# A new order of max pieces, weighings and projections in the first phase of an attention and feed-forward kernel

## What was changed

The same operations are issued in another order on three engines; `T_AT`, the place of the transposition of the next head's maxima among the pieces, goes from 6 to 4. The number of pieces behind an operation is given with it (`then`).

```diff
--- before.py
+++ after.py
@@ -76,7 +76,7 @@
 SLOTS = 2 * len(PIECES) + 1
 
 
-T_AT = 6
+T_AT = 4
 AHEAD = 2 * SLOTS - 1
 
 
@@ -710,43 +710,54 @@
                         piece(g + 2, k, slot + slot_of(k))
                     count += n
 
-                def next_scores(kb, beside):
+                def next_scores(kb, i, then):
                     follow = (g, kb) if kb < 8 else (g + 1, 0)
-                    for i in range(2):
-                        if follow[0] < ALL:
-                            scores(follow[0], follow[1], i)
-                        pieces(beside[i])
-
-                def weigh(kb, beside):
-                    for n in range(len(halves(kb))):
-                        values(g, kb, n)
-                        pieces(beside[n])
-
-                def unit(e):
-                    for part_of in range(2):
-                        extra(g, e, part_of)
-                        pieces(1)
-
-                next_scores(1, (1, 1))
-                weigh(0, (1, 1))
+                    if follow[0] < ALL:
+                        scores(follow[0], follow[1], i)
+                    pieces(then)
+
+                def weigh(kb, n, then):
+                    values(g, kb, n)
+                    pieces(then)
+
+                def unit(e, part_of, then):
+                    extra(g, e, part_of)
+                    pieces(then)
+
+                next_scores(1, 0, 1)
+                next_scores(1, 1, 1)
+                weigh(0, 0, 1)
+                next_scores(2, 0, 1)
+                weigh(0, 1, 1)
                 if g == ALL - 2:
                     max_transpose(g + 1, slot)
-                next_scores(2, (1, 1))
-                weigh(1, (0, 1))
-                next_scores(3, (1, 1))
-                weigh(2, (0, 1))
-                next_scores(4, (1, 1))
-                unit(0)
-                weigh(3, (0, 1))
-                next_scores(5, (0, 1))
-                unit(1)
-                next_scores(6, (0, 1))
-                weigh(4, (0,))
-                weigh(5, (1,))
-                next_scores(7, (0, 2))
-                next_scores(8, (1, 1))
-                weigh(6, (0,))
-                weigh(7, (0,))
+                next_scores(2, 1, 1)
+                weigh(1, 0, 2)
+                weigh(1, 1, 0)
+                next_scores(3, 0, 1)
+                next_scores(3, 1, 1)
+                weigh(2, 0, 0)
+                weigh(2, 1, 1)
+                next_scores(4, 0, 0)
+                weigh(3, 0, 1)
+                weigh(3, 1, 1)
+                next_scores(4, 1, 1)
+                unit(0, 0, 0)
+                unit(0, 1, 1)
+                next_scores(5, 0, 1)
+                next_scores(5, 1, 0)
+                unit(1, 0, 1)
+                unit(1, 1, 0)
+                next_scores(6, 0, 0)
+                next_scores(6, 1, 1)
+                weigh(4, 0, 1)
+                weigh(5, 0, 0)
+                next_scores(7, 0, 0)
+                next_scores(7, 1, 2)
+                next_scores(8, 0, 1)
+                next_scores(8, 1, 1)
+                weigh(6, 0, 1)
+                weigh(7, 0, 0)
 
             b = nb - 1
             pe.wait_ge(exp_done, done(ALL * 16))
@@ -1234,22 +1245,25 @@
 
             for g in range(ALL):
                 b, h = divmod(g, HEADS)
-                for kb in range(8):
-                    exps(g, kb)
-                    if kb == 0 and g:
-                        copy_out(g - 1, 1)
-                    if kb == 1 and g:
-                        invert(g - 1)
-                        if h % 4 == 1 and g > 4:
-                            over_time(g // 4 - 1)
-                    if kb == 4:
-                        extra_first(g, 0)
-                    if kb == 5:
-                        extra_second(g, 0)
-                        extra_first(g, 1)
-                    if kb == 6:
-                        copy_out(g, 0)
-                        extra_second(g, 1)
+                exps(g, 0)
+                if g:
+                    copy_out(g - 1, 1)
+                exps(g, 1)
+                if g:
+                    invert(g - 1)
+                    if h % 4 == 1 and g > 4:
+                        over_time(g // 4 - 1)
+                exps(g, 2)
+                exps(g, 3)
+                exps(g, 4)
+                extra_first(g, 0)
+                exps(g, 5)
+                extra_second(g, 0)
+                extra_first(g, 1)
+                exps(g, 6)
+                copy_out(g, 0)
+                exps(g, 7)
+                extra_second(g, 1)
             copy_out(ALL - 1, 1)
             invert(ALL - 1)
             over_time(nb * 4 - 1)
@@ -1616,23 +1630,25 @@
                     for k in range(24):
                         if k == T_AT:
                             copy_maxima(g + 1, slot + k)
-                        if k == T_AT + 1 and g:
+                        if k == 8 and g:
                             normalise(g - 1)
                         piece(g + 2, k, slot + slot_of(k))
-                        if k == 9 and h % 4 == 1 and g > 4:
+                        if k == 11 and h % 4 == 1 and g > 4:
                             over_time(g // 4 - 1)
-                        if k == 13:
+                        if k == 15:
                             extra(g, 0)
                         if k == 17:
                             extra(g, 1)
                         if h % 4 == 0 and g:
-                            if k == 15:
+                            if k == 13:
                                 sum_group(g // 4 - 1)
-                            if 20 <= k <= 21:
-                                half_statistics(g // 4 - 1, k - 20)
-                            if k == 23:
+                            if k == 14:
+                                half_statistics(g // 4 - 1, 0)
+                            if k == 16:
+                                half_statistics(g // 4 - 1, 1)
+                            if k == 18:
                                 statistics(g // 4 - 1)
-                        if h == 4 and b and k == 21:
+                        if h == 4 and b and k == 17:
                             divide(b - 1, 0)
                         if h == 5 and b and k == 3:
                             divide(b - 1, 1)
```

## What the kernel has to compute

```python
att1 = jnp.einsum('bhqd,bhkd->bhqk', q1, k1) * scale     # q1, k1: head size 16
att2 = jnp.einsum('bhqd,bhkd->bhqk', q2, k2) * scale
att1 = jax.nn.softmax(jnp.where(mask, att1, neg), axis=-1)  # mask: causal
att2 = jax.nn.softmax(jnp.where(mask, att2, neg), axis=-1)
att = att1 - lam[None] * att2
y = jnp.einsum('bhqk,bhkd->bhqd', att, v)                # v: head size 32
...
yn = ((yr - mean) * jax.lax.rsqrt(var + EPS)).reshape(b, H, t, NC)   # over time
out = jnp.einsum('btf,of->bto', y2, Wc)
```

## The kernel as it stood

| | before |
|---|---|
| time, median of 3 | 6137.9 us (6137.58 to 6144.04) |
| profiled execution, its own time | 6143.95 us |
| its span | 6141.9 us |
| PE busy | 5830.0 us (95%) |
| PEld busy | 2637.5 us (43%) |
| DVE busy | 4145.9 us (68%) |
| ACT busy | 3460.2 us (56%) |
| POOL busy | 910.1 us (15%) |

### Its profile

The page is one execution under the profiler, slowest core; times in us unless marked ns, Lnnn a source line. Parts: engine busy times, 40 slices in busy tenths (PEclk is TensorE's granted clock), DMA queues, the critical chain, the costliest instruction groups (busy, mean ns, idle before and its releaser), DMA issues.

```text
span 6141.9 us, 146596 instructions
## 1 busy us (share of the span) xinstructions
PE 5830.0 (95%) x58112; PEld 2637.5 (43%) x58112; DVE 4145.9 (68%) x10780; ACT 3460.2 (56%) x6980; POOL 910.1 (15%) x1873
## 2 busy tenths in 40 slices
PE   8999999999999999998699999999999999999985
PEld 3343434344343434433344444444444444444432
DVE  5777777777777777775566666666666666666633
ACT  4666666666666666665355555555555555555532
POOL 2222222222222222211000000000000000000000
PEclk9999999999999999999799999999999999999997
DMA  3333333332323333231100000000000000000004
GB/s 67 52 52 61 52 61 51 57 57 49 66 51 62 51 56 57 48 60 33 64 8 14 15 8 14 14 8 15 12 27 15 11 11 15 11 11 15 11 28 144
DMA packets 137129, 232.17 MB, mean 38 GB/s; under 512 B 40476, under 2 KB 40604, under 8 KB 135680
## 3 DMA queue, kind: packets, MB, share of 16 engines
q1 hardware_dynamic: 136448, 222.83, 17.5%
HBM read 53.86 MB, written 33.55 MB: 14 GB/s over the span
## 4 chain that ended last, share of the span: by engine, by line
PE 81%; issue 6%; DVE 6%; ACT 4%; DMA 2%; POOL 1%; SPq 0%; POOLq 0%; ACTq 0%; DVEq 0%
PE ps L548 21%; PE ps L677 14%; PE ps L769 12%; PE ps L908 5%; PE ps L938 5%; PE ps L925 5%; PE ps L835 5%; PE ps L855 4%; PE ps L843 4%; ACT pt L1179 3%; DVE mc L1542 2%; PE ps L875 2%; PE ps L813 1%; PE ps L822 1%; DVE junk L1538 1%
## 5 line engine op out<-in xcount | busy, mean ns | idle before, releaser
L1179 ACT ACTIVATE pt<-ps 128x1024 f32<-128x1024 f32 (+7 forms) x2048 | 1235.7, 652 | 747.5 <-PE ps L548 525.5
L1538 DVE CUSTOM_DVE_ANT_0 junk<-ps,causal 128x128 bf16<-128x128 f32 (+3 forms) x2048 | 989.2, 487 | 439.7 <-PE ps L548 422.7
L548 PE MATMUL ps<-kt,qt 96*32 96x512 bf16 (+3 forms) x12288 | 1066.9, 332 | 100.0 <-DVE mc L1542 55.8
L677 PE MATMUL ps<-pt,ones 128*32 128x512 f32 (+3 forms) x6144 | 1151.1, 489 | 0.0
L677 PE MATMUL ps<-pt,vs 128*32 128x512 f32 (+3 forms) x3072 | 1147.6, 489 | 0.0
L677 PE MATMUL ps<-pt,va 128*32 128x512 f32 (+3 forms) x3072 | 1144.2, 487 | 0.5 <-POOL pt L1952 0.4
L548 PE MATMUL ps<-qt,kt 98*32 98x512 bf16 (+3 forms) x12288 | 827.9, 328 | 42.0 <-ACT pt L1179 32.7
L769 PE MATMUL ps<-wqkv,xs 128*128 128x512 f32 x1536 | 786.1, 621 | 13.8 <-DMA wqkv<-in_wqkv 13.8
L1542 DVE TENSOR_REDUCE mc<-ps 128x1 f32<-128x512 f32 x1024 | 704.8, 688 | 99.7 <-PE ps L548 77.0
L1952 POOL TENSOR_SCALAR_AFFINE_SELECT pt<-pt 128x256 f32<-128x256 f32 x1024 | 454.9, 444 | 2139.2 <-ACT pt L1179 2139.2
L548 PEld LDWEIGHTS ps<-kt,qt 96*32 96x32 bf16 x12288 | 347.9, 94 | 893.9 <-DVE mc L1538 429.4
(11 more groups left out here) (147 smaller groups left out, 8570.0 us busy)
## 6 DMA issues: line engine op xcount, KB each, us to landing
qt<-part SPq DMA_DIRECT2D x768, 64.0 KB, 2.4
kt<-part SPq DMA_DIRECT2D x768, 64.0 KB, 2.5
ya<-wy SPq DMA_DIRECT2D x128, 128.0 KB, 2.3
yb<-wy SPq DMA_DIRECT2D x128, 128.0 KB, 2.3
xs<-between_phases SPq DMA_DIRECT2D x32, 512.0 KB, 3.9
between_phases<-xo SPq DMA_DIRECT2D x32, 512.0 KB, 2.8
xt<-in_x SPq DMA_DIRECT2D x16, 512.0 KB, 6.0
between_phases<-z SPq DMA_DIRECT2D x16, 512.0 KB, 2.8
```

The source lines that it names most:

```text
L548: mmi = pe.matmul(ps[32 * q:32 * q + 32, bank, lo:hi], weights[:, 32 * q:32 * q + 32], moving, start=start, stop=stop)
L677: mmi = pe.matmul(ps[32 * q:32 * q + 32, 4 + half, lo - half * 512:hi - half * 512], w, probs(kb)[:, i, lo - first(kb):hi - first(kb)], st ...
L1179: act.activation(probs(kb)[:, i, kb * P - first(kb):1024 - first(kb)], ps[:, 2 * i:2 * i + 2, :].rearrange("p a q -> p (a q)")[:, kb * P:1 ...
L1538: ins = dve.tensor_tensor_reduce(out=junk[:, bank - 6, 0:w], in0=ps[:, bank, 0:w], in1=causal[:, 512 - w:512], scale=1.0, scalar=NEG, op0= ...
```

## Expected

The prediction took TensorE, with gaps, to bound the first phase. Gains of 22, 19 and 16 us, 57 us together, less 15 us for new waits, led to 6096 us, range 6045 to 6148.

## Timing with the edit

Change in run time: -3.1%.

The changed kernel takes 5951.3 us (median of 4, 5948.3 to 5958.6) against 6139.4 us for the kernel before in the same comparison: a ratio of 0.9694, 95% interval 0.9683 to 0.9706, or 188 us less. This is faster than the whole of the predicted range.

What follows compares the result with a forecast made beforehand.

Steps and rivals of the forecast that it cites:

- TensorE bounds the first phase with gaps, only waits can go, the second phase keeps its time.: First phase: TensorE's lines hold 76% of the chain of waits; no instruction changes, and the second phase keeps its time.
- ScalarE's copy of a projection put behind the last exponentials of a head, 22 us.: Head's end: TensorE waits 0.47 us for exponentials behind ScalarE's copy; moving it saves 0.35 us in 64 heads, 22 us.
- One piece moved to between the last two weighings, as work for TensorE beside the next head's first exponentials, 19 us.: Last two weighings: a moved maximum piece fills a TensorE gap with about 0.15 us of work in 128 heads, 19 us.
- VectorE holds a piece only behind its sum of a finished group of heads, in every fourth head; the sum and the statistics put elsewhere give 16 us.: Every fourth head: VectorE's 1.43 us sum makes TensorE wait 0.53 us; moving it and the statistics saves 16 us.
- 15 us off for block 3, weighed before the projection that covered it, and for two pieces that follow each other directly.: Block 3's weighing loses the projection covering its exponentials and mask, and two pieces adjoin: 15 us taken off the gain.
- The strongest way to the other side, 0.6 us more for block 3 in each head, 6195 us.: Block 3's weighing waits about 0.6 us a head for late ScalarE, no head-end gain: near 6195 us; chance of slower 0.16.

## Afterwards

### Why the prediction was wrong

The main cause of the measured outcome: TensorE's maximum pieces (scores computed only for VectorE's row maximum, 24 in a head) wait far less for VectorE, because long operations now stand between them (weighings, which multiply the values by the masked exponentials, and projections) and VectorE's other work fits those places. Pieces are written to two PSUM banks in turn, so a piece needs the bank of the piece two before and waits until VectorE has read it, 0.69 us for 512 columns against 0.21 us of TensorE. In the kernel before pieces stood with only a score between them, and VectorE's 1.22 us normalise (the scaling of the head before) stood ahead of a reading that was needed soon. These waits, worked out from the start times of TensorE's operations, fell from 1.77 to 0.56 us a head, 155 us over 128 heads, of 188 us measured.

It took two parts of the change together. With the old numbers of pieces behind each weighing and projection put back alone the kernel took 6097 us, with VectorE's old order put back alone 6095 us, against 5951 us for the change and 6138 us before. VectorE's new order alone, in the kernel before, gave 40 us (6102 against 6142 us in the same comparison); all of the change but VectorE's order, the new place of the transposition included, gave 43 us (6138 less 6095). Together they give 188 us, so about 105 us come only when both are there. The place of the transposition was not put back alone, and what it is worth stays open. One number of VectorE's order, normalise ahead of piece 8 instead of piece 7, is worth 81 us in the changed kernel (6033 us with it put back), since piece 9 otherwise waits 0.95 us in each head.

Point by point:

- *TensorE bounds the first phase with gaps, only waits can go, the second phase keeps its time.* Right, but for a small thing: some of GpSimd's masks take longer in the changed kernel (block 2 below). The second phase starts 191.5 us earlier and the rest of the span differs by 2 us.
- *ScalarE's copy of a projection put behind the last exponentials of a head, 22 us.* Right in kind and a little small: with the copy put back alone the kernel lost 32 us.
- *One piece moved to between the last two weighings, as work for TensorE beside the next head's first exponentials, 19 us.* Not tested alone. The wait of the second score of the next head's block 1 fell from 0.20 to 0.10 us a head, 13 us. But with the old numbers of pieces put back, that piece at its old place included, the first score of block 0 waited only 0.14 us a head, against 0.28 us in the changed kernel; so part of this is given back, and the net stays open. All waits of scores together fell by 0.39 us a head, 50 us, where these two terms had 41 us.
- *VectorE holds a piece only behind its sum of a finished group of heads, in every fourth head; the sum and the statistics put elsewhere give 16 us.* This is the step that failed: not for the size of this term, but because it was the only one for VectorE, where 155 us were to be had. The term itself came out about right: pieces 18 and 20 together, which wait behind the sum and the statistics, went from 0.16 to 0.11 us a head, and piece 0, which waits behind the late statistics and the division of one head in 16, from 0.08 to 0.01 us, 15 us in all. Left out were the waits of the pieces in the other places: pieces 8, 9, 10, 12 and 21 went from 1.12 to 0.14 us a head, 125 us. They had waited behind VectorE's readings, its normalise and, in some heads, its group norm over time and its readings of projections. The prediction read a single idle gap of 0.53 us of TensorE and multiplied it by 32; it took the gaps that the timeline marks for the waits. The idle time that names VectorE is only 46 us between 100 and 2500 us of the kernel before (38.2 us behind L1542 and 7.3 us behind L1538), as the modelled end of a matmul hides a wait of up to about 0.2 us behind each; by start times pieces wait 1.77 us in each of the 108 heads of that stretch, 191 us. The chain of waits had the right size and the prediction quoted it in part: VectorE's readings of pieces, normalise and the copy of maxima were 5.0 + 1.6 + 1.0 + 0.8 = 8.4% of 2700 us, 227 us, and by start times the pieces waited 1.77 x 128 = 227 us. The step from "mc 5.0%" to 16 us was never argued.
- *15 us off for block 3, weighed before the projection that covered it, and for two pieces that follow each other directly.* It didn't happen: that weighing waits 0.01 us a head, and so does piece 7, which follows piece 6 directly. A wait for GpSimd's mask did come, at block 2 and in three heads of 16, 0.9 us in each: 0.17 us a head on average, 22 us. In these heads ScalarE has two more operations ahead of block 2's exponentials, so the mask begins later, while VectorE's normalise is running, and takes 1.28 us instead of 0.41 us.
- *The strongest way to the other side, 0.6 us more for block 3 in each head, 6195 us.* It would have needed ScalarE to be behind at block 3; the trace shows no head in which that weighing waits.

That wait at block 2, in the changed kernel (start, length, engine, operation, idle before and releaser):

```profile
1426.11 1.22 DVE L1577 TENSOR_TENSOR wy<-ev,wy 64x1024 f32<-64x1024 f32 x1
...
1426.32 1.27 POOL L1968 TENSOR_SCALAR_AFFINE_SELECT pt<-pt 128x256 f32<-128x256 f32 x1 [2.89 <-ACT pt L1190]
...
1427.64 0.40 PE L677 MATMUL ps<-pt,va 128*32 128x256 f32 x1 [0.73 <-POOL pt L1968]
```

The mask of block 2 begins at 1426.32, 0.21 us after normalise, and lasts 1.27 us; the weighing begins when it has ended. In the next head the mask begins before normalise and takes the usual time:

```profile
1450.14 0.41 POOL L1968 TENSOR_SCALAR_AFFINE_SELECT pt<-pt 128x256 f32<-128x256 f32 x1 [2.46 <-ACT pt L1190]
...
1450.36 1.27 DVE L1577 TENSOR_TENSOR wy<-ev,wy 64x1024 f32<-64x1024 f32 x1
```

Of heads 16 to 111, the mask of block 2 took 1.3 us in 18, and there the weighing waited 0.9 us; it took 0.4 us in the other 78, and there the weighing waited 0.01 us.

How TensorE's share misleads shows in one row of each kernel. Busy time by engine from 100 to 2600 us, first the kernel before, then the changed kernel (stretch, its length, then PE, PEld, DVE, ACT and POOL with their number of instructions, the granted clock, the share of the DMA engines and GB/s):

```profile
100.00:2600.00 2500.00, 2394.29 (x39309) 1015.44 (x39305) 1891.83 (x5485) 1599.11 (x2636) 605.71 (x1132) 1.00 0.31 55
```

```profile
100.00:2600.00 2500.00, 2444.75 (x41849) 1114.53 (x41845) 2024.36 (x5878) 1703.42 (x2814) 645.52 (x1206) 1.00 0.33 59
```

TensorE's matmuls went from 39309 to 41849 in the same 2500 us, 6.5% more work, while its busy time rose by 2.1%. Its share of 96% before looked like 4% of room; the waits by start times were 2.92 of 22.2 us, 13%. The Trainium skill ("Perfetto Trace Analysis", Identifying the Most-Contended Engine) says that matmul busy time is not a good measure of how close a kernel is to its limit, since matmuls are pipelined, and points to the share of peak FLOPs and the busy share of weight loads instead. The trace agrees on matmul busy time, which rose by 2.1% for 6.5% more matmuls; the busy time of weight loads rose from 1015 to 1115 us, 9.8%. In the kernel before weight loads stood at 41% of the stretch and matmuls at 96%.

### What to carry to other kernels

Where one engine fills two banks in turn and another reads them three times more slowly, put a long operation of the first engine between each two fills, and put the reader's other long work behind the reading that is needed soonest. Count everything that takes a turn of the banks, such as the transposition here. Judge such an order by both engines' lists together: each half of it was worth about 40 us here and the whole 188 us. Size the waits of a pipelined engine from start times or from the chain of waits, not from its idle time.

### What was not expected of the hardware

TensorE looked 96% busy while 13% of its time was waiting, since the shown length of a matmul (0.39 us for four of 512 columns side by side) is nearly twice the distance at which the next ones begin (0.21 us). And the transfer of a finished head into `ya` and `yb` became visible: the sum, now two pieces earlier, waits 0.64 us for it in the head shown, and the chain of waits of the changed kernel puts 1.0% of 2600 us, 26 us, on that transfer. It delays VectorE's readings behind it; piece 20 waits about 0.5 us by start times in two of the four such heads of an input (0.73 us in the one shown), and how much of that comes from the transfer was not separated.

GpSimd's mask and VectorE's normalise did not run side by side when normalise was first. Of 24 masks that began while normalise ran in the changed kernel, each took 1.3 us and ended 0.3 us after normalise; with VectorE's old order put back all 118 such masks took 1.4 us and also ended 0.3 us after it. Of 94 masks in the changed kernel during which normalise began, each took the usual 0.4 us. TensorE's wait of 0.9 us for such masks shows that they really ended late. So the order on VectorE also decides when GpSimd is done. Why the two get in each other's way, no run here shows.
